# Constant scales for an LSTM's recurrent weights, rounded to 16 bits part by part, in place of scales from their maximum

## The chip, the cores and the metric

The kernel runs on the 8 cores of one Trainium2 chip; each core has 4 of the 32 sequences and all the weights. The metric is the device time in microseconds of the slowest core. Smaller is better. TensorE is the matmul engine, VectorE (DVE in rows), ScalarE (ACT), GpSimd (POOL) and SyncE (SP) are the others; SP issues the DMA transfers.

## What is computed

One LSTM layer with a residual: the input x (32 sequences, 256 steps, 256 features) plus the layer's output. Sizes here: T = D = H = 256.

```python
xW = jnp.einsum('ntd,dg->ntg', x, Wx) + b
def step(carry, xw_t):
    prev_h, prev_c = carry
    a = xw_t + prev_h @ Wh
    i = sigmoid(a[:, :H]);  f = sigmoid(a[:, H:2*H])
    o = sigmoid(a[:, 2*H:3*H]);  g = tanh(a[:, 3*H:])
    next_c = f * prev_c + i * g
    next_h = o * tanh(next_c)
    return (next_h, next_c), next_h
# c0 = 0, h0 = cond_1024
return x + hs
```

Wx and Wh are standard normal numbers divided by 16 (the root of 256), in float32.

## The kernel before

**Tiling.** The 256 steps of a sequence are cut into 16 segments of 16 places. All segments run at once, as 64 columns (16 segments by 4 sequences), with guessed start states; the program then sweeps over the places again, each segment starting from the end of the one before it in the last sweep, until results agree. `PLAN` holds four sweeps: places 8 to 15, then 0 to 15 twice, then 0 to 13, which makes 54 steps, numbered t = 0 to 53. The first 20 are coarse (one 16-bit product per weight), those behind use more parts. Step 0 has no recurrent product, so step 1 is the first that reads Wh. At the end each engine reads a verdict (`leave_if_agreed`): when sweeps agree it ends, otherwise it branches to a general path of 16 more exact steps.

**A step.** On TensorE, `inject` puts the projected input into three PSUM banks through a matmul with a scaled identity (`eye_coarse`, L603), then `recur` adds Wh times the state (L615) for banks IFG0, IFG1 and O. ScalarE takes sigmoid and tanh (L463, L465, L468), VectorE makes c (L808, L813, L818), ScalarE tanh of c (L472), and VectorE the next state, scaled by 2^14 in float16 (`fresh_h`, L767). Behind that each engine does its share of the projection of x, tile by tile, spread over steps 2 to 20 by `STEP_PRODUCTS`.

**Ahead of step 1.** There is no scheduler: each engine runs its program in the order in which it is written, and waits on semaphores. SP issues all loads at the start, in this order: Wx block 0, x places 8 to 15, Wx block 1, bias, identity, four pieces of Wh (block k, part), h0, x places 0 to 7. TensorE runs 8 warm-up matmuls, branches over the general path, runs `WARM_UP` = 20 more, and then the 16 products of `FIRST_PRODUCTS` (8 tiles, each from two blocks k, L534): tile numbers are regions of gates, and a tile is complete when its k = 1 product is. ScalarE rounds x block 1 and half of Wx block 1, then takes the gates of step 0 straight from the tiles (L439) and copies the tiles to `xw_coarse` in SBUF (L434); VectorE shares these copies (L732). Copies are split in pieces FEW (the first 4 places) and REST_OF_HALF.

**The scale.** float16 needs Wh scaled. VectorE takes the largest magnitude of each of the four pieces (L884) and of the four results (L902), keeps its power of two (L904), TensorE turns the column of 128 into a row (L692), VectorE takes the largest (L908), TensorE sends it to all partitions (L695), and VectorE works out `w_scale`, `full_scale`, `w_unscale` and `un_scale` (L912 to L918). Only then come the scaled identity `eye_coarse` (L921) and the rounded weights `wh_hi`, by VectorE (L922, L923) and ScalarE (L513). Between these stand bridges of 3 and 8 warm-up matmuls. GpSimd makes the low part of Wx (`wx_lo`, L401), rounds half of x (L406), and splits h0 (L410 to L418).

## Time and profile before

| what | us |
|---|---|
| median of 3 runs | 159.48 (159.06 to 159.84) |
| the profiled execution | 158.38 |
| its span on core 4, one of the two slowest | 156.6 |
| spans of the eight cores | 153.9, 156.0, 155.6, 156.0, 156.6, 156.3, 154.3, 156.6 |
| VectorE busy, core 4 | 110.8 |
| ScalarE busy, core 4 | 91.1 |
| GpSimd busy, core 4 | 16.9 |

The span runs from a core's first to its last instruction; the execution's time also has what lies around it, 1.8 us here. Times in views are microseconds from the span's start. Busy times count instructions that compute; matmuls are pipelined, so their ends are modelled. A bracket behind a row gives the idle time of the engine ahead of it and what ended it.

### The profile page before, as it was taken

The page shows a single profiled execution, that of the slowest core. Times are in us where ns is not written, and L with a number is a line of the kernel's source. Part 1 is how long each engine was busy: PE and PEld are TensorE (multiplying, and loading weights), DVE is VectorE, ACT ScalarE, POOL GpSimd, SP SyncE. Part 2 cuts the span into 40 slices and gives each one's busy share as a digit, 9 for nine tenths or more (in the row PEclk, how much of TensorE's full clock was granted, in tenths as well). Part 3 has the DMA queues.
Part 4 walks back from the last instruction along what each step waited for, and adds up shares of the span by engine and source line. Part 5 has one row for each costly group of instructions (what it writes and reads, how often), then busy time and mean ns, then how long its engine had stood idle before and what let it go on. Part 6 is the DMA issues. An engine that isn't in the chain of part 4 may idle for free.

```text
span 156.6 us, 6281 instructions; the slowest of 8 cores (153.9 to 156.6 us)
## 1 busy us (share of the span) xinstructions
PE 144.8 (92%) x2454; PEld 121.5 (78%) x2454; DVE 110.8 (71%) x563; ACT 91.1 (58%) x434; POOL 16.9 (11%) x33
## 2 busy tenths in 40 slices
PE   6269978989999999999999999999999999999992
PEld 2025634657878777789899999999999999999981
DVE  1139678999899887775876676576667767776686
ACT  3020768777877867765746555565565554554542
POOL 6056150000000000000000000000012122121120
PEclk9969999999999999999999999999999999999998
DMA  3899300000000000000000000000000102002010
GB/s 65 158 271 205 141 0 6 2 0 4 0 4 2 0 4 0 4 2 4 0 6 4 0 4 4 0 4 8 0 4 4 57 0 72 6 0 73 4 67 19
DMA packets 2340, 4.74 MB, mean 30 GB/s; under 512 B 512, under 2 KB 896, under 8 KB 2304
## 3 DMA queue, kind: packets, MB, share of 16 engines
q1 hardware_dynamic: 2304, 4.27, 10.4%
q8 instruction: 21, 0.34, 1.0%
q14 instruction: 15, 0.12, 0.3%
HBM read 3.22 MB, written 1.05 MB: 27 GB/s over the span
## 4 chain that ended last, share of the span: by engine, by line
PE 84%; DVE 8%; issue 5%; ACT 2%; DVEq 0%
PE psum L615 38%; PE psum L603 20%; PE psum L534 18%; PE psum L527 7%; DVE xw_coarse L732 2%; PE psum L558 1%; DVE prod L813 1%; DVE prod L808 1%; ACT sig_if L463 1%; ACT tanh_c L472 1%; DVE x_lo L737 1%; DVE c L818 1%; DVE h_hat L767 1%; DVE ones L725 0%; PE psum L708 0%
## 5 line engine op out<-in xcount | busy, mean ns | idle before, releaser
L615 PE MATMUL psum<-h_hat,wh_hi 128*128 128x64 f16 x848 | 53.7, 193 | 1.0 <-DVE h_hat L767 1.0
L463 ACT ACTIVATE sig_if<-psum 128x128 f32<-128x128 f32 x106 | 29.8, 281 | 32.1 <-PE psum L615 31.9
L615 PEld LDWEIGHTS psum<-h_hat,wh_hi 128*128 128x128 f16 x848 | 38.9, 97 | 2.3 <-DVE h_hat L767 1.8
L615 PE MATMUL psum<-h_hat,wh_lo 128*128 128x64 f16 x544 | 40.1, 192 | 0.0
L808 DVE TENSOR_TENSOR prod<-sig_if,c 128x64 f32<-128x64 f32 x104 | 23.2, 223 | 22.7 <-ACT sig_if L463 22.7
L603 PE MATMUL psum<-xw_hi,eye_scaled 128*128 128x192 f32 (+1 forms) x102 | 32.9, 324 | 0.7 <-ACT tanh_g L465 0.7
L472 ACT ACTIVATE tanh_c<-c 128x64 f32<-128x64 f32 x104 | 20.9, 248 | 16.4 <-DVE c L818 16.4
L615 PEld LDWEIGHTS psum<-h_hat,wh_lo 128*128 128x128 f16 x544 | 29.3, 97 | 0.0
L603 PE MATMUL psum<-xw_lo,eye_scaled 128*128 128x192 f32 (+1 forms) x102 | 27.8, 273 | 0.0
L465 ACT ACTIVATE tanh_g<-psum 128x64 f32<-128x64 f32 x106 | 24.4, 230 | 0.0
L813 DVE TENSOR_TENSOR prod<-sig_if,tanh_g 128x64 f32<-128x64 f32 x106 | 23.1, 218 | 0.0
L615 PE MATMUL psum<-delta,wh_hi 128*128 128x64 f16 x528 | 22.5, 193 | 0.0
L534 PE MATMUL psum<-x_hi,wx_hi 128*128 128x512 f32 x64 | 20.6, 422 | 0.3 <-DVE x_hi L851 0.3
L384 POOL TENSOR_TENSOR y_sb<-h_f,x_sb 128x128 f32<-128x128 f32 x16 | 7.3, 454 | 121.9 <-DVE h_f L762 121.9
L603 PEld LDWEIGHTS psum<-xw_hi,eye_scaled 128*128 128x128 f32 x102 | 19.4, 190 | 1.0 <-ACT tanh_g L465 0.6
L615 PEld LDWEIGHTS psum<-delta,wh_hi 128*128 128x128 f16 x528 | 18.7, 97 | 1.4
L603 PEld LDWEIGHTS psum<-xw_lo,eye_scaled 128*128 128x128 f32 x102 | 19.6, 192 | 0.0
L527 PE MATMUL psum<-ones 128*128 128x512 bf16 x42 | 13.1, 471 | 5.8 <-issue 4.2
L818 DVE TENSOR_TENSOR c<-prod 128x64 f32<-128x64 f32 x104 | 18.4, 218 | 0.0
L762 DVE TENSOR_TENSOR h_f<-sig_o,tanh_c 128x64 f32<-128x64 f32 x68 | 12.6, 225 | 6.2 <-ACT tanh_c L472 6.2
L468 ACT ACTIVATE sig_o<-psum 128x128 f32<-128x128 f32 x53 | 16.4, 309 | 0.0
L527 PEld LDWEIGHTS psum<-ones 128*128 128x128 bf16 x42 | 4.4, 115 | 12.9 <-issue 8.9
(84 smaller groups left out, 169.2 us busy)
## 6 DMA issues: line engine op xcount, KB each, us to landing
wx_raw<-Wx SPq DMA_DIRECT2D x2, 512.0 KB, 8.0
x_sb<-x SPq DMA_DIRECT2D x2, 512.0 KB, 8.8
wh_raw<-Wh SPq DMA_DIRECT2D x4, 256.0 KB, 8.9
...
bias_sb<-bias SPq DMA_DIRECT2D x1, 4.0 KB, 8.1
```

Of the source, the lines that this page charges most:

```text
L463: nc.scalar.activation(sig_if[:, m].rearrange("p f c -> p (f c)"), gate_psum(s, m)[:, 0:2 * COLS], ACT.Sigmoid, scale=unscale).then_inc(s_ ...
L465: nc.scalar.activation(tanh_g[:, m], gate_psum(s, m)[:, 2 * COLS:3 * COLS], ACT.Tanh, scale=unscale).then_inc(s_tanh_g[m], 1)
L468: nc.scalar.activation(sig_o[:].rearrange("p m c -> p (m c)"), gate_psum(s, BLOCKS)[:, 0:2 * COLS], ACT.Sigmoid, scale=unscale).then_inc(s ...
L472: nc.scalar.activation(tanh_c[:, m], own(c_of(s), m), ACT.Tanh).then_inc(s_tanh_c[m], 1)
L527: nc.tensor.matmul(psum[:, 0], ones[:, 0:P], ones[:, :], start=True, stop=True, skip_group_check=True)
L534: return nc.tensor.matmul(to, weights[:, k, r], inputs[:, k, places(half)], start=start, stop=False, skip_group_check=True)
L603: nc.tensor.matmul(gate_psum(s, bank)[:, 0:len(regions) * COLS], eye_part[:, :], part[:, s.place, regions[0]:regions[-1] + 1].rearrange("p ...
L615: done = nc.tensor.matmul(gate_psum(s, bank)[:, at * COLS:(at + 1) * COLS], weights[:, k, r], state[:, k, first:first + COLS], start=False ...
L762: nc.vector.tensor_tensor(h_f32[s.sweep % 2][:, s.place, m], sig_o[:, m], tanh_c[:, m], ALU.mult).then_inc(s_h[m], 1)
L808: nc.vector.tensor_tensor(prod[:, m, F], sig_if[:, m, F], c_from[:, m, state], ALU.mult).then_inc(s_prod[m], 1)
L813: nc.vector.tensor_tensor(prod[:, m, I], sig_if[:, m, I], tanh_g[:, m], ALU.mult).then_inc(s_prod[m], 1)
L818: nc.vector.tensor_tensor(own(c_of(s), m), prod[:, m, I], prod[:, m, F], ALU.add).then_inc(s_c[m], 1)
```

## The change

The scale of Wh becomes the constant 2^13 (`W_SCALE`), and that of the injected projection 2^27 (`FULL_SCALE`). What depended on the maximum now needs no wait for it:

- VectorE scales and rounds a quarter of Wh as soon as it has landed (`scale_wh`); block 1's parts come behind the first state, and ScalarE takes the two regions of gate o of block 1. TensorE waits for each part where step 1 first reads it.
- `eye_coarse` is made when the identity has landed. h0 is split on GpSimd ahead of its rounding of x.
- ScalarE rounds both blocks of x (places 8 to 15), VectorE makes x_lo ahead of its cast of Wx block 1.
- The maxima of the four pieces stay: two ahead of step 1, two in steps 19 and 20 (`WMAX_AT`). They are compared with 4 (`W_LIMIT`), and the flags join the final count of the verdict as four more columns. With a larger weight the general path runs; it now works out scales from the maximum and redoes the projection of place 0.
- `WARM_UP` goes from 20 to 3, the bridges ahead of step 1 from 3 + 8 to 13 in one piece behind the copy of tile 0, and the first products run over all tiles of block 0, then of block 1.

The diff, without the general path:

```diff
-WARM_UP = 20
-BRIDGE = (3, 8)
+WARM_UP = 3
+BRIDGE = (3, 13)
...
+W_SCALE = 2.0 ** 13
+W_LIMIT = 4.0
+FULL_SCALE = W_SCALE * H_SCALE
...
+WMAX_AT = (19, 20)
...
-FIRST_PRODUCTS = [(0, tile) for tile in range(5)] + [(1, 0), (1, 1), (1, 2), (0, 5), (1, 3), (0, 6), (1, 4), (0, 7), (1, 5), (1, 6), (1, 7)]
+FIRST_PRODUCTS = [(k, tile) for k in range(BLOCKS) for tile in range(REGIONS)]
...
+            pool.wait_ge(s_small, 16)
+            nc.gpsimd.tensor_scalar(h0_scaled[:, :], h0_sb[:, :], 1.0 / W_SCALE, None, ALU.mult).then_inc(s_h0, 1)
+            pool.wait_ge(s_h0, 1)
+            nc.gpsimd.tensor_copy(h0_parts[:, 0], h0_scaled[:, :]).then_inc(s_h0, 1)
             pool.wait_ge(s_x[0], 16)
             nc.gpsimd.tensor_copy(x_hi[:, 1, places(0)], x_sb[:, places(0), 1]).then_inc(s_xhi[0][1], 1)
-
-            pool.wait_ge(s_small, 16)
-            pool.wait_ge(s_scale, 5)
-            nc.gpsimd.tensor_scalar(h0_scaled[:, :], h0_sb[:, :], w_unscale[:, 0:1], None, ALU.mult).then_inc(s_h0, 1)
...
             act.wait_ge(s_x[1], 16)
-            nc.scalar.activation(x_hi[:, 1, places(1)], x_sb[:, places(1), 1], ACT.Copy).then_inc(s_xhi[1][1], 1)
+            for k in range(BLOCKS):
+                nc.scalar.activation(x_hi[:, k, places(1)], x_sb[:, places(1), k], ACT.Copy).then_inc(s_xhi[1][k], 1)
...
-            act.wait_ge(s_scale, 3)
-            nc.scalar.activation(wh_hi[:, 1, CUT_BY_DVE:], wh_raw[:, 1, CUT_BY_DVE:], ACT.Copy, scale=w_scale[:, 0:1]).then_inc(s_whi["act"], 1)
+            act.wait_ge(s_wh[1][1], 16)
+            nc.scalar.activation(wh_hi[:, 1, R_O[0]:], wh_raw[:, 1, R_O[0]:], ACT.Copy, scale=W_SCALE).then_inc(s_whi["act"], 1)
...
                     pe.wait_ge(s_hi[0], t)
+                    if t == 1:
+                        pe.wait_ge(s_whi["dve"], 2)
                     recur(s, IFG0, 0)
                     pe.wait_ge(s_hi[1], t)
+                    if t == 1:
+                        pe.wait_ge(s_whi["dve"], 3)
                     recur(s, IFG0, 1).then_inc(s_ifg[0], 1)
                     recur(s, IFG1, 0)
+                    if t == 1:
+                        pe.wait_ge(s_whi["dve"], 4)
                     recur(s, IFG1, 1).then_inc(s_ifg[1], 1)
                     recur(s, O, 0)
+                    if t == 1:
+                        pe.wait_ge(s_whi["act"], 1)
...
-            coarse_copied(pe, (0, TOP_BANK), WHOLE)
-            keep_warm(BRIDGE[0])
-            pe.wait_ge(s_eye_in, 16)
-            pe.wait_ge(s_wmax, W_PIECES + 3)
...
+            coarse_copied(pe, (0,), WHOLE)
             keep_warm(BRIDGE[1])
             pe.wait_ge(s_eye_coarse, 1)
             inject(MAIN[1])
             pe.wait_ge(s_zero, 5)
-            pe.wait_ge(s_whi["dve"], BLOCKS)
-            pe.wait_ge(s_whi["act"], 1)
...
+                    if s.sweep == LAST_SWEEP and s.place == 0:
+                        dve.wait_ge(s_wmax, W_PIECES)
+                        nc.vector.tensor_scalar(small[:, DELTA_CHUNKS:], w_max_of[:, 0:W_PIECES], W_LIMIT, float(VIEWS), ALU.is_le, ALU.mult).then_inc(s_check, 1)
...
+                    if t in WMAX_AT:
+                        largest(1, WMAX_AT.index(t))
...
-            dve.wait_ge(s_x[1], 16)
-            nc.vector.tensor_copy(x_hi[:, 0, places(1)], x_sb[:, places(1), 0]).then_inc(s_xhi[1][0], 1)
+            rest_x(1, 0)
+            rest_x(1, 1)
             dve.wait_ge(s_wx[1], 16)
             nc.vector.tensor_copy(wx_hi[:, 1, gate_blocks(0)], wx_raw[:, 1, gate_blocks(0)]).then_inc(s_wxhi["dve"], 1)
...
+            dve.wait_ge(s_eye_in, 16)
+            nc.vector.tensor_scalar(eye_coarse[:, :], eye_sb[:, :], FULL_SCALE, None, ALU.mult).then_inc(s_eye_coarse, 1)
+
+            def scale_wh(k, part, regions):
+                dve.wait_ge(s_wh[k][part], 16)
+                nc.vector.tensor_scalar(wh_hi[:, k, regions], wh_raw[:, k, regions], W_SCALE, None, ALU.mult).then_inc(s_whi["dve"], 1)
...
```

VectorE ahead of step 1, before, behind the maxima (`top_pow2` and `w_pow2` are the largest power of two, `w_max_of` holds the maxima of pieces, `c` and `h_hat` the states of step 0):

```order
L891 TENSOR_TENSOR c<-sig_if,tanh_g 128x64 [waits tanh_g1_ready,sig_if1_ready]
L908 TENSOR_REDUCE top_pow2<-psum 1x1 [waits row_powers_in_one_row]
L732 TENSOR_SCALAR xw_coarse<-psum,bias_sb 128x4x64 [waits coarse_projection_in_psum,bias_loaded]
L912 COPY w_pow2<-psum 128x1 [waits largest_power_in_all_rows]
L913 RECIPROCAL w_inv<-psum 128x1
L915 TENSOR_SCALAR w_scale<-w_inv 128x1 [waits scale_steps]
L916 TENSOR_SCALAR full_scale<-w_inv 128x1
L917 TENSOR_SCALAR w_unscale<-w_pow2 128x1
L918 TENSOR_SCALAR un_scale<-w_pow2 128x1
L921 TENSOR_SCALAR eye_coarse<-eye_sb,full_scale 128x128 [waits scale_steps,eye_loaded]
L922 TENSOR_SCALAR wh_hi<-wh_raw,w_scale 128x1024
L923 TENSOR_SCALAR wh_hi<-wh_raw,w_scale 128x256
```

The same place in the change (here and below the line numbers are those of the changed file; 965 is `scale_wh`, 909 a maximum):

```order
L965 TENSOR_SCALAR wh_hi<-wh_raw 128x512 [waits wh00_loaded]
L971 TENSOR_TENSOR c<-sig_if,tanh_g 128x64 [waits tanh_g0_ready,sig_if0_ready,states_zeroed]
L909 TENSOR_REDUCE w_max_of<-wh_raw 128x1 [waits wh00_loaded]
L965 TENSOR_SCALAR wh_hi<-wh_raw 128x512 [waits wh01_loaded]
L971 TENSOR_TENSOR c<-sig_if,tanh_g 128x64 [waits tanh_g1_ready,sig_if1_ready]
L909 TENSOR_REDUCE w_max_of<-wh_raw 128x1 [waits wh01_loaded]
L767 TENSOR_SCALAR xw_coarse<-psum,bias_sb 128x4x64 [waits coarse_projection_in_psum,bias_loaded]
L767 TENSOR_SCALAR xw_coarse<-psum,bias_sb 128x4x64 [waits coarse_projection_in_psum,sig_o_ready]
L802 SCALAR_TENSOR_TENSOR h_hat<-sig_o,tanh_c 128x64 [waits tanh_c0_ready]
L802 SCALAR_TENSOR_TENSOR h_hat<-sig_o,tanh_c 128x64 [waits tanh_c1_ready]
L965 TENSOR_SCALAR wh_hi<-wh_raw 128x512 [waits wh10_loaded]
L965 TENSOR_SCALAR wh_hi<-wh_raw 128x256 [waits wh11_loaded]
```

The chain of maxima and scales has left the list, two maxima stand between the scalings of block 0, and the copies of tiles and the two `h_hat` now come ahead of the scalings of block 1.

TensorE ahead of step 1, before, behind the first products (`eye_coarse` with `xw_coarse` is the injection, `h_hat` with `wh_hi` the first recurrent product):

```order
L527 MATMUL psum<-ones 128x512 [waits xw_coarse_by_act]
L527 MATMUL psum<-ones 128x512 x2
L692 MATMUL psum<-eye_sb,row_pow2 1x128 [waits w_max_ready,eye_loaded]
L695 MATMUL psum<-top_pow2,ones 128x1 [waits largest_row_power_ready]
L527 MATMUL psum<-ones 128x512 x8
L603 MATMUL psum<-xw_coarse,eye_coarse 128x192 [waits xw_coarse_by_dve,tanh_g0_ready,xw_coarse_by_act,eye_coarse_ready]
L603 MATMUL psum<-xw_coarse,eye_coarse 128x192 [waits tanh_g1_ready]
L603 MATMUL psum<-xw_coarse,eye_coarse 128x128 [waits sig_o_ready]
L615 MATMUL psum<-h_hat,wh_hi 128x64 [waits wh_hi_by_act,h_or_delta0_ready,wh_hi_by_dve,states_zeroed]
L615 MATMUL psum<-h_hat,wh_hi 128x64 x2
L615 MATMUL psum<-h_hat,wh_hi 128x64 [waits h_or_delta1_ready]
```

And in the change, from the warm-up on:

```order
L544 MATMUL psum<-ones 128x512 x3
L551 MATMUL psum<-x_hi,wx_hi 128x512 [waits x_hi10_ready,wx_hi_by_dve] x8
L551 MATMUL psum<-x_hi,wx_hi 128x512 [waits x_hi11_ready,wx_hi_by_act,wx_hi_by_dve] x8
L544 MATMUL psum<-ones 128x512 [waits xw_coarse_by_act]
L544 MATMUL psum<-ones 128x512 x12
L620 MATMUL psum<-xw_coarse,eye_coarse 128x192 [waits xw_coarse_by_dve,tanh_g0_ready,xw_coarse_by_act,eye_coarse_ready]
L620 MATMUL psum<-xw_coarse,eye_coarse 128x192 [waits tanh_g1_ready]
L620 MATMUL psum<-xw_coarse,eye_coarse 128x128 [waits sig_o_ready]
L632 MATMUL psum<-h_hat,wh_hi 128x64 [waits wh_hi_by_dve,h_or_delta0_ready,states_zeroed]
L632 MATMUL psum<-h_hat,wh_hi 128x64 x2
L632 MATMUL psum<-h_hat,wh_hi 128x64 [waits wh_hi_by_dve,h_or_delta1_ready]
L632 MATMUL psum<-h_hat,wh_hi 128x64 x5
```

The two small matmuls of the maximum are gone, the bridges stand in one piece, and the waits for `wh_hi` have moved from the front of the recurrent product into it.

## Rows read from the trace of the kernel before

**Rows 1.** the page, part 1, busy time of the whole span on core 4

```profile
PE 144.8 (92%) x2454; PEld 121.5 (78%) x2454; DVE 110.8 (71%) x563; ACT 91.1 (58%) x434; POOL 16.9 (11%) x33
```

**Rows 2.** span and granted clock of the cores

```profile
core 0: 153.9 us, clock 0.995
...
core 4: 156.6 us, clock 0.987
```

**Rows 3.** timeline, first matmuls of step 1 on cores 0 and 4 (start, us busy)

```profile
20.05 0.38 PE L603 MATMUL psum<-xw_coarse,eye_coarse 128*128 128x192 f16 x3 [0.70 <-DVE xw_coarse L732]
...
22.76 0.38 PE L603 MATMUL psum<-xw_coarse,eye_coarse 128*128 128x192 f16 x3 [0.70 <-DVE xw_coarse L732]
```

**Rows 4.** chain of waits in order of time, core 4 (start, us, what)

```profile
9.37 5.83 PE psum L527 x19
15.21 3.67 PE psum L534 x16
...
23.36 0.29 ACT sig_if L463
```

**Rows 5.** timeline of core 4, VectorE from the first piece of Wh on

```profile
15.11 1.93 DVE L884 TENSOR_REDUCE w_max_of<-wh_raw 128x1 f32<-128x512 f32 x3 [0.31 <-DMA wh_raw<-Wh]
...
17.93 0.23 DVE L891 TENSOR_TENSOR c<-sig_if,tanh_g 128x64 f32<-128x64 f32 x1 [0.89 <-ACT tanh_g L439]
18.07 0.68 DVE L884 TENSOR_REDUCE w_max_of<-wh_raw 128x1 f32<-128x512 f32 x1
...
21.09 0.76 DVE L922 TENSOR_SCALAR wh_hi<-wh_raw,w_scale 128x1024 f16<-128x1024 f32 x1
21.77 0.34 DVE L923 TENSOR_SCALAR wh_hi<-wh_raw,w_scale 128x256 f16<-128x256 f32 x1
...
22.03 0.47 DVE L732 TENSOR_SCALAR xw_coarse<-psum,bias_sb 128x256 f16<-128x256 f32 x1
...
22.43 0.34 DVE L767 SCALAR_TENSOR_TENSOR h_hat<-sig_o,tanh_c 128x64 f16<-128x64 f32 x2
```

**Rows 6.** timeline of core 4, ScalarE: x_hi, first gate, tanh of c, last copies

```profile
9.80 0.63 ACT L491 ACTIVATE x_hi<-x_sb 128x512 fp32r<-128x512 f32 x1 [7.58 <-DMA x_sb<-x]
...
16.69 0.31 ACT L439 ACTIVATE sig_if<-psum,bias_sb 128x64 f32<-128x64 f32 x1 [5.04 <-PE psum L534]
...
20.05 0.41 ACT L508 ACTIVATE tanh_c<-c 128x64 f32<-128x64 f32 x2
...
20.34 0.84 ACT L434 ACTIVATE xw_coarse<-psum,bias_sb 128x256 f16<-128x256 f32 x2
```

**Rows 7.** GpSimd and VectorE at once: tile x_sb and timeline of core 4, timeline of core 2

```profile
L737 DVE TENSOR_TENSOR x_lo<-x_sb,x_hi x4: 683/684/2833, 11.4 to 29.6; 128x512 fp32r<-128x512 f32 x4
...
11.79 2.46 POOL L401 TENSOR_TENSOR wx_lo<-wx_raw,wx_hi 128x1024 fp32r<-128x1024 f32 x1 [1.64 <-ACT wx_hi L493]
...
18.32 0.61 POOL L406 CAST x_hi<-x_sb 128x512 fp32r<-128x512 f32 x1 [4.07 <-DMA x_sb<-x]
...
18.10 0.45 DVE L891 TENSOR_TENSOR c<-sig_if,tanh_g 128x64 f32<-128x64 f32 x1
```

**Rows 8.** TensorE while it warms up, core 4: timeline and windows (span of time, busy, granted clock)

```profile
9.80 0.15 PEld L527 LDWEIGHTS psum<-ones 128*128 128x128 bf16 x1 [0.28 <-issue]
10.22 0.15 PEld L527 LDWEIGHTS psum<-ones 128*128 128x128 bf16 x1 [0.28 <-issue]
...
12.50:13.00 0.50, 0.50 (x4) 0.96 0.75 175
```

**Rows 9.** tile wh_raw on core 4: its transfers, first and last issue

```profile
L366 SPq DMA_DIRECT2D wh_raw<-Wh x4: 432/944/1409, 5.6 to 8.5; - x4
...
DMA to landing us min/median/max: 8.3/8.8/9.4
```

**Rows 10.** timeline of core 4, VectorE at the start of steps 20 and 21

```profile
70.99 0.23 DVE L808 TENSOR_TENSOR prod<-sig_if,c 128x64 f32<-128x64 f32 x1 [0.98 <-ACT sig_if L463]
...
74.59 0.22 DVE L808 TENSOR_TENSOR prod<-sig_if,c 128x64 f32<-128x64 f32 x1 [1.13 <-ACT sig_if L463]
```

More of the change, by code:

```diff
@@ L228, in lstm_residual @@
         agrees = sb("agrees", [P, VIEWS, BLOCKS, COLS], BF16)
-        small = sb("small", [P, DELTA_CHUNKS], BF16)
+        small = sb("small", [P, DELTA_CHUNKS + W_PIECES], BF16)
         ones = sb("ones", [P, BANK], BF16)
@@ L456, in renew, with run @@
                                      scale=H_SCALE).then_inc(s_hat, 1)
-            def run(steps):
+            def run(steps, unscale):
                 for s in steps:
@@ L487, in _ @@
             with general_path(act, "act"):
-                run(REST)
+                act.wait_ge(s_all_scale, 6)
+                act.reg_load(general_unscale, un_scale[0:1, 0:1].bitcast(I32))
+                act.wait_ge(s_redo, 1)
+                for r in range(REGIONS):
+                    nc.scalar.activation(xw_hi[:, 0, r], redo_psum(r), ACT.Identity, bias=bias_sb[:, r:r + 1]).then_inc(s_redo_hi, 1)
+                run(REST, general_unscale)
             act.wait_ge(s_x[1], 16)
-            nc.scalar.activation(x_hi[:, 1, places(1)], x_sb[:, places(1), 1], ACT.Copy).then_inc(s_xhi[1][1], 1)
+            for k in range(BLOCKS):
+                nc.scalar.activation(x_hi[:, k, places(1)], x_sb[:, places(1), k], ACT.Copy).then_inc(s_xhi[1][k], 1)
             act.wait_ge(s_wx[1], 16)
@@ L679, in _ @@
             with general_path(pe, "pe"):
+                pe.wait_ge(s_pow2, 2)
+                nc.tensor.matmul(psum[0:1, TOP_BANK, 0:P], top_half(row_pow2)[:, 0:1], top_half(eye_sb)[:, 0:P], start=True, stop=True,
+                                 skip_group_check=True).then_inc(s_row, 1)
+                pe.wait_ge(s_row_max, 1)
+                nc.tensor.matmul(psum[:, TOP_BANK, P:P + 1], ones[0:1, 0:P], top_half(top_pow2)[:, 0:1], start=True, stop=True,
+                                 skip_group_check=True).then_inc(s_all_max, 1)
+                pe.wait_ge(s_all_scale, 6)
+                pe.wait_ge(s_again, 3)
+                pe.wait_ge(s_h0_again, 2 + PARTS)
+                for r in range(REGIONS):
+                    for k in range(BLOCKS):
+                        for weights, inputs in ((wx_hi, x_hi), (wx_hi, x_lo), (wx_lo, x_hi)):
+                            nc.tensor.matmul(redo_psum(r), weights[:, k, r], inputs[:, k, 0], start=(k == 0 and weights is wx_hi and inputs is x_hi),
+                                             stop=False, skip_group_check=True)
+                        for parts, weights in ((PARTS, wh_hi), (PARTS - 1, wh_lo)):
+                            for part in range(parts):
+                                done = nc.tensor.matmul(redo_psum(r)[:, 0:ROWS], weights[:, k, r], h0_parts[:, part, k * ROWS:(k + 1) * ROWS],
+                                                        start=False, stop=False, skip_group_check=True)
+                done.then_inc(s_redo, 1)
+                pe.wait_ge(s_redo_lo, REGIONS)
                 inject(REST[0])
@@ new lines, in _ @@
+                nc.vector.tensor_tensor(h0_rest[:, :], h0_scaled[:, :], h0_parts[:, 0], ALU.subtract).then_inc(s_h0_again, 1)
+                dve.wait_ge(s_h0_again, 3)
+                nc.vector.tensor_copy(h0_parts[:, 1], h0_rest[:, :]).then_inc(s_h0_again, 1)
+                dve.wait_ge(s_h0_again, 4)
+                nc.vector.tensor_tensor(h0_parts[:, 2], h0_rest[:, :], h0_parts[:, 1], ALU.subtract).then_inc(s_h0_again, 1)
+                dve.wait_ge(s_redo_hi, REGIONS)
+                for r in range(REGIONS):
+                    nc.vector.scalar_tensor_tensor(xw_lo[:, 0, r], redo_psum(r), bias_sb[:, r:r + 1], xw_hi[:, 0, r].bitcast(F32),
+                                                   ALU.add, ALU.subtract).then_inc(s_redo_lo, 1)
@@ L928, in _ @@
             fresh_h(MAIN[0], 1)
+            scale_wh(1, 0, gate_blocks(0))
+            scale_wh(1, 1, slice(gate_blocks(1).start, R_O[0]))
             run(MAIN[1:])
@@ L948, in _ @@
             dve.wait_ge(s_count, 1)
-            nc.vector.tensor_reduce(verdict[:, :], psum[0:1, 0, 0:agrees.shape[2] * agrees.shape[3] + DELTA_CHUNKS], AX_X,
+            nc.vector.tensor_reduce(verdict[:, :], psum[0:1, 0, 0:agrees.shape[2] * agrees.shape[3] + DELTA_CHUNKS + W_PIECES], AX_X,
                                     ALU.min).then_inc(s_verdict, 1)
```

115 lines of the change are left out of this document (58 added, 57 removed).

## The prediction

> **What bounds the kernel now.** I read the busy times first, then the spans of the cores, then the chain of waits and the timeline of the first 24 us of core 4, the core that ended last. TensorE is busy for 144.8 of core 4's 156.6 us [rows 1, 2], so from there on nothing but an earlier start of the recurrence can help much: the change takes no matmul out of a step. That the start is worth its full time can be read by comparing cores, which run the same program but get their data and their instructions at different times. Step 1 (the first injection, the `eye_coarse` matmuls) begins at 20.05 us on core 0 and at 22.76 us on core 4 [rows 3]. Their spans are 153.9 and 156.6 us [rows 2], so what follows takes 133.85 and 133.84 us. The other six cores lie on the same line within 0.1 us. **A microsecond gained ahead of step 1 is a microsecond of the span**, and the price of every edit there can be read on core 4 alone.
>
> What holds step 1 back is seen in the chain: 20 warm-up matmuls (9.37, 5.83 us in the row, the first of them began a little earlier), then the 16 first products, then bridges, the two small matmuls of the maximum and a run of VectorE work, and the first sigmoid of step 1 at 23.36 [rows 4]. Two strands run side by side. TensorE's products start late because of the warm-up, although ScalarE has block 0 of x_hi at 9.80 + 0.63 = 10.43 [rows 6]. VectorE starts on the first piece of Wh at 15.11, having waited for its DMA, but can't scale anything before all four pieces are reduced, merged and sent through TensorE: the first scaling stands at 21.09 [rows 5]. So 6 us pass between the first piece's arrival and its use.
>
> **The change, part by part.**
>
> *Warm-up 20 to 3.* The half clock paces these 512-column matmuls at 10.22 - 9.80 = 0.43 us; the granted clock is 0.96 of full (2.4 GHz) in the stretch from 12.5 on, so it rose at about 12.5 [rows 8]. The three that are left end by 10.5 and products can start at about 10.5, when x_hi is there. At half clock I cost a product like a warm-up, 0.43: 4.7 of them by 12.5, the other 3.3 of block 0 at about 0.25 (15.21 to 18.88 covers the last of 16, 3.67 us [rows 4]), so block 0 ends at 13.3. Block 1 of wx_hi is no hindrance: x_hi's second block ends at 11.1, x_lo takes 0.68, the cast of 512 columns less than the 0.76 of 1024 [rows 5, 7], 12.5 in all. With all of block 0 ahead of block 1 the first gate's tile is complete at 13.6. ScalarE's first gate moves from 16.69 to 13.7, 3.0 us; its run behind that is gapless and unchanged, so tanh of c moves from 20.05 to 17.05 and the last copies end at 21.18 - 3.0 = 18.2 instead of 21.18 [rows 6]. Its share of wh_hi shrinks from 768 to 256 columns, at most 0.5 us, beside VectorE's.
>
> *Bridges.* 3 + 8 around the maximum become 13 in one piece. Products end at 13.3 + 8 x 0.25 = 15.3, and 13 matmuls at half of 0.43 take 2.8: TensorE is free at 18.1. That is just in time, and costs nothing as long as the full clock is there.
>
> *The maximum off the path, constant scales.* VectorE's new list behind the first piece, from 15.11, by distances between starts [rows 5]: a scaling of 1024 columns 21.77 - 21.09 = 0.68 and of 256 columns 22.03 - 21.77 = 0.26, so 0.40 for 512 by the same line; a maximum 1.93 / 3 = 0.64; c 18.07 - 17.93 = 0.14; a copy 22.43 - 22.03 = 0.40; two h_hat 0.34. Scaling, c, maximum, twice: 2 x (0.40 + 0.14 + 0.64) = 2.36, to 17.47. Two copies: 18.27. Two h_hat (they wait for tanh of c at 17.3, which is over): 18.61. Scaling of 512 and 256 columns of block 1: 0.40 + 0.34, to 19.35. The last piece of Wh was issued at 8.5 and landed 8.3 to 9.4 later, 16.8 to 17.9 [rows 9], in time for that. The injection came 0.26 behind the end of copy 6 (22.50 to 22.76), now at 18.55; the first sigmoid came 0.60 behind that [rows 3, 4], 19.15, and the two scalings that now stand between h_hat and the second half of TensorE's work add some 0.25: **19.4 instead of 23.36, 4.0 us earlier**.
>
> *The order on VectorE and GpSimd.* In front of all this VectorE takes x_lo before the cast of wx_hi, `eye_coarse` moves up, and GpSimd's second wx_lo starts when that cast is done, at 12.2 instead of 11.79. One x_lo took 2.83 us instead of 0.68, and it is the one that ran beside GpSimd's wx_lo (11.79, 2.46) [rows 7]. Its new place avoids that, but a scaling that falls before 14.7 will wait instead. On core 4 the first piece arrives later than that, so it costs nothing there; on a core where it lands earlier the list above starts at 14.7 to 15. The Trainium skill, "SBUF — State Buffer", section "SBUF: two separate sides", has VectorE and GpSimd lock one shared port pair for a whole instruction, the loser blocking fully; the long x_lo agrees. *What meets it later:* GpSimd's cast of the second half of x is tied to a DMA and stays near 18.32 to 18.93, now beside VectorE's h_hat and scalings instead of beside its wait. On core 2 a c beside that cast took 0.45 instead of 0.23 [rows 5, 7]. The loss is between 0 and the cast's 0.61; I take 0.3, since only part of it can overlap. The h0 split now has its scale as a constant and moves up by itself; its first reader is in step 2.
>
> *Later work.* Two maxima go into steps 19 and 20. VectorE sat idle for 0.98 and 1.13 us before the sigmoids of the steps that follow [rows 10]; 0.68 fits into each, so nothing. If that cover were gone, 0.68 each. The flag over four columns, four more columns in the final count and its reduction are worth 0.15 us at worst, the whole of a small VectorE instruction, and mostly hidden under TensorE. The general path grows, and isn't entered with these weights.
>
> **Sum.** -4.0 + 0.3 = -3.7 us. The profiled execution took 158.38 us, giving 154.7. The median of the three runs is 159.48, 1.1 above, giving **155.8 us**.
>
> **The rivals.**
>
> *A. TensorE becomes the gate (gain of 2.5).* The clock rises late. On core 4 it rose in the middle of an unbroken warm-up; now there are three matmuls, a gap until x_hi, and products. On cores whose x comes later than TensorE's instructions the gap is longer. If all 16 products run at half clock they end at 10.5 + 16 x 0.43 = 17.4, the bridge at 20.2, and step 1 begins there instead of at 22.76: -2.5, 157.0 us. For it: 17 warm-ups gone. Against: the products themselves keep TensorE busy. The Trainium skill, "TensorE: Matmul & The Clock Gate", section "The HAM clock gate", says that the throttled clock is the default and sustained activity releases it; that is the direction of this rival, and on core 4 the clock did rise under steady matmuls.
>
> *B. Slower than before.* The same mechanism further on: the half clock outlasts the 13 bridges. They then take 13 x 0.43 = 5.6, from 17.4 to 23.0, past 22.76 by 0.2, and steps 1 and 2 start at half rate: the 0.60 from injection to sigmoid [rows 3, 4] doubles in each. 0.2 + 2 x 0.6 = +1.4, 160.9. It decides only once the clock comes back after the twelfth bridge or so, on the slowest core. Nothing in the trace shows so long a half clock.
>
> *C. Hidden by data.* The second half of x, or the last piece of Wh, lands late enough to set the start: x by 22 us instead of 18.3, or Wh by 21. The four pieces of Wh took 8.3 to 9.4 us each [rows 9], and one would have to take over 12. About 159.3, no change.
>
> *D. The change doesn't do what it says.* The verdict sends the kernel to the general path, which redoes 16 steps: 53 steps take 133.85 us now, 2.5 each, so some 40 us more, about 196. The weights would have to exceed 4, while they are standard normal over 16.
>
> *E. More than forecast.* No collision with GpSimd and a core whose pieces of Wh are early: the list starts at 14.8 and ends at 19.0, -4.3 to -4.6 and 155.0.
>
> **How the numbers follow.** Forecast 0.64, E 0.12, A 0.17, C 0.03, B and D 0.04. The range goes from 154.6, E less 0.4, to 157.4, A plus 0.4, as the three runs lie 0.4 about their median; it leaves out C, B and D. About 0.5% (0.8 us) is what a measurement of this kernel can tell from no change. Forecast, E and A are all faster by more: 0.93; same 0.03, slower 0.04.
>
> **What would show it.** Right: first product at 10.5 and the first gate near 13.7 on a core like core 4; no idle over 0.2 us on VectorE between the first scaling and h_hat; the first sigmoid of step 1 at 19.2 to 19.9; span less start of step 1 still near 133.9, if the start is counted on a sigmoid; steps 19 to 21 as long as before. Wrong: bridges that end after VectorE's copy of tile 6 (A, B); a wait for Wh or x in front of VectorE after 17 us (C); a scaling or h_hat of over 0.5 us beside GpSimd (the collision mis-sized); steps 1 to 5 longer than before, so that the start's gain isn't kept.

## The result, and the profile after

The changed kernel takes 155.14 us (median of four runs), the kernel before 159.31 beside it. One of the four runs, at 166.08, was in a slow state, with a granted clock of 0.83 on two cores, and runs like it are left out of every comparison and mean here and below. The other three lie between 154.97 and 155.23. The ratio is 0.973, with a 95% interval of 0.970 to 0.977: 4.2 us faster. The forecast was 155.8 with a range of 154.6 to 157.4.

| | before | after |
|---|---|---|
| the profiled execution | 158.38 | 155.05 |
| its span, slowest core | 156.6 | 153.2 |
| spans of all cores | 153.9 to 156.6 | 151.0 to 153.2 |
| first sigmoid of step 1, slowest core profiled | 23.36 | 19.77 |

Of the spans the lowest and the highest are, in the view of cores:

```profile
core 2: 151.0 us, clock 0.989
...
core 5: 153.2 us, clock 0.986
```

The chain of waits of core 5, the slowest (start, us, what), answers to [rows 4]:

```profile
4.56 9.03 DMA eye_sb<-eye
...
13.62 1.44 DVE eye_coarse L960
...
15.74 0.41 DVE wh_hi L965
...
16.29 0.36 DVE w_max_of L909
...
17.36 0.59 DVE w_max_of L909
17.95 0.80 DVE xw_coarse L767 x2
...
18.99 0.38 PE psum L620 x3
...
19.77 0.29 ACT sig_if L476
```

No warm-up and no step of the scale's computation is in it any more; of the maxima the two of block 0 still are, between the scalings. It starts at a DMA, goes through VectorE's `eye_coarse` and its list, and reaches the first sigmoid at 19.77 instead of 23.36. That is 3.6 us, and the spans differ by 3.4. The timeline of core 5 shows what stands beside it (start, us busy); it answers to [rows 5, 6, 7]:

```profile
10.48 4.91 PE L551 MATMUL psum<-x_hi,wx_hi 128*128 128x512 f32 x16
...
13.34 2.40 POOL L416 TENSOR_TENSOR wx_lo<-wx_raw,wx_hi 128x1024 fp32r<-128x1024 f32 x1 [3.22 <-ACT wx_hi L512]
13.62 2.21 DVE L960 TENSOR_SCALAR eye_coarse<-eye_sb 128x128 bf16<-128x128 f32 x1 [0.63 <-DMA eye_sb<-eye]
13.87 0.32 ACT L452 ACTIVATE sig_if<-psum,bias_sb 128x64 f32<-128x64 f32 x1 [0.67 <-PE psum L551]
...
15.74 0.41 DVE L965 TENSOR_SCALAR wh_hi<-wh_raw 128x512 f16<-128x512 f32 x1
...
17.55 0.82 ACT L447 ACTIVATE xw_coarse<-psum,bias_sb 128x256 f16<-128x256 f32 x2
17.87 0.86 DVE L767 TENSOR_SCALAR xw_coarse<-psum,bias_sb 128x256 f16<-128x256 f32 x2
...
18.93 0.61 DVE L965 TENSOR_SCALAR wh_hi<-wh_raw 128x512 f16<-128x512 f32 x2
...
18.99 0.38 PE L620 MATMUL psum<-xw_coarse,eye_coarse 128*128 128x192 f16 x3 [0.79 <-DVE xw_coarse L767]
...
19.91 0.61 POOL L425 CAST x_hi<-x_sb 128x512 fp32r<-128x512 f32 x1
...
20.08 0.52 DVE L843 TENSOR_TENSOR prod<-sig_if,c 128x64 f32<-128x64 f32 x1 [0.54 <-ACT sig_if L476]
```

The products start at 10.48 and the first gate at 13.87. VectorE's first scaling of Wh stands at 15.74, right behind the 2.21 us in which `eye_coarse`, a quarter of a microsecond of work, sat beside GpSimd's `wx_lo` (13.34 to 15.74). VectorE's copies end at 18.73 and the injection comes 0.26 later, its last scaling ends at 19.54 and the sigmoid comes 0.23 later. GpSimd's cast at 19.91 then holds the first product of step 1 for 0.52 instead of 0.22.

Core 7 looks different; its timeline, TensorE, ScalarE (L447) and VectorE (L965, L767):

```profile
10.41 5.42 PE L551 MATMUL psum<-x_hi,wx_hi 128*128 128x512 f32 x16 [0.80 <-ACT x_hi L510]
...
12.37 2.29 DVE L965 TENSOR_SCALAR wh_hi<-wh_raw 128x512 f16<-128x512 f32 x1 [0.31 <-DMA wh_raw<-Wh]
...
15.67 2.98 PE L544 MATMUL psum<-ones 128*128 128x512 bf16 x13
...
17.38 0.86 DVE L767 TENSOR_SCALAR xw_coarse<-psum,bias_sb 128x256 f16<-128x256 f32 x2
...
17.90 0.91 ACT L447 ACTIVATE xw_coarse<-psum,bias_sb 128x256 f16<-128x256 f32 x2
...
18.91 0.38 PE L620 MATMUL psum<-xw_coarse,eye_coarse 128*128 128x192 f16 x3 [0.26 <-ACT xw_coarse L447]
```

VectorE was done with its copies at 18.24. ScalarE's last copy ended at 18.81 and the injection came 0.10 behind it; the bridge ended at 18.65. On this core ScalarE's strand is the last one. So it was on cores 0, 2, 3 and 6 too, while cores 1, 4 and 5 end on VectorE's copy. The three strands are within 0.75 us of one another on every core. On the five cores of ScalarE the injection comes 4.55 to 4.57 us behind the first gate (14.34 and 18.91 here), so there the products, which give the first gate, set the start. GpSimd's `wx_lo` blocked VectorE here too, but in the first scaling of Wh: 2.29 us instead of 0.41, and 1.41 and 2.65 on cores 0 and 6. It cost nothing on them, as VectorE then still had to wait for the gates, by 0.92 us on core 7.

Steps 20 and 21, where the two late maxima ended up, in the timeline of core 5; they answer to [rows 10]:

```profile
67.57 0.23 DVE L843 TENSOR_TENSOR prod<-sig_if,c 128x64 f32<-128x64 f32 x1 [0.38 <-ACT sig_if L476]
...
71.18 0.23 DVE L843 TENSOR_TENSOR prod<-sig_if,c 128x64 f32<-128x64 f32 x1 [0.54 <-ACT sig_if L476]
```

The idle time has shrunk from 0.98 and 1.13 us to 0.38 and 0.54, by 0.6 each, and hasn't gone.

### The profile page after: what moved, and what is told of

Read it like the earlier page. It is cut to its first block, busy times and chain, and to the rows that moved or that the text cites. A ratio compares the mean times of both kernels' runs of the same rounds, so it can differ in the third digit from the quotient of the medians.

```text
span 153.2 us, 6237 instructions; the slowest of 8 cores (151.0 to 153.2 us)
## 1 busy us (share of the span) xinstructions
PE 141.6 (92%) x2437; PEld 120.2 (78%) x2437; DVE 109.1 (71%) x556; ACT 91.2 (59%) x435; POOL 16.5 (11%) x33
## 4 chain that ended last, share of the span: by engine, by line
PE 77%; DVE 9%; DMA 6%; issue 3%; SPq 2%; ACT 2%; DVEq 0%
PE psum L632 39%; PE psum L620 21%; PE psum L551 16%; DMA eye_sb<-eye 6%; DVE xw_coarse L767 2%; PE psum L575 1%; DVE prod L848 1%; SPq L376 1%; DVE prod L843 1%; DVE eye_coarse L960 1%; ACT sig_if L476 1%; ACT tanh_c L485 1%; DVE x_lo L772 1%; DVE c L853 1%; DVE h_hat L802 1%
## 5 line engine op out<-in xcount | busy, mean ns | idle before, releaser
L551 PE MATMUL psum<-x_hi,wx_hi 128*128 128x512 f32 x64 | 21.4, 436 | 0.4 <-DVE x_hi L889 0.3
L620 PEld LDWEIGHTS psum<-xw_hi,eye_scaled 128*128 128x128 f32 x102 | 19.4, 190 | 1.0 <-ACT tanh_g L478 0.6
L544 PE MATMUL psum<-ones 128*128 128x512 bf16 x27 | 8.8, 481 | 5.5 <-issue 3.8
L551 PEld LDWEIGHTS psum<-x_hi,wx_hi 128*128 128x128 f32 x64 | 11.2, 199 | 2.8 <-issue 1.0
```

The lines of the kernel that those rows point to most:

```text
L544: nc.tensor.matmul(psum[:, 0], ones[:, 0:P], ones[:, :], start=True, stop=True, skip_group_check=True)
L551: return nc.tensor.matmul(to, weights[:, k, r], inputs[:, k, places(half)], start=start, stop=False, skip_group_check=True)
L620: nc.tensor.matmul(gate_psum(s, bank)[:, 0:len(regions) * COLS], eye_part[:, :], part[:, s.place, regions[0]:regions[-1] + 1].rearrange("p ...
```

## The experiments

All times are medians, and ratios are against the kernel before, run beside them on the same chip. The slowest of eight cores depends on which core got its data and its clock late, so I also give the mean of the eight spans over all runs of a kernel: 152.49 for the changed one (6 runs). The experiments ran in four series, 1 to 4, 5 to 8, 9 and 10, and 11, in which the kernel before had a mean span of 156.15, 155.99, 155.90 and 155.90; differences across series are that much less certain. From run to run the mean scatters by 0.08 to 0.36 (standard deviation).

**1. The warm-up alone.** The kernel before with one number changed.

```diff
-WARM_UP = 20
+WARM_UP = 3
```

> The kernel before with 3 warm-ups in place of 20 and nothing else. Theory (two strands side by side, both must shrink): products start near 10.5, but VectorE's four maxima still begin at 15 us and the scale chain behind them is as long, so only about 1.1 us is gained: 158.2 where before is 159.3, ratio 0.993. Rival 1 (the warm-up held everything): 3.5 to 4 us, ratio 0.976. Rival 2 (the scales held everything): ratio 1.000.

158.59 us, ratio 0.995 (0.992 to 0.998), mean span 155.41. On its core 3, in the timeline:

```profile
10.35 6.06 PE L534 MATMUL psum<-x_hi,wx_hi 128*128 128x512 f32 x16 [0.69 <-DVE x_hi L876]
...
14.59 1.86 DVE L884 TENSOR_REDUCE w_max_of<-wh_raw 128x1 f32<-128x512 f32 x3
...
18.40 1.90 PE L527 MATMUL psum<-ones 128*128 128x512 bf16 x8
...
19.32 0.76 DVE L922 TENSOR_SCALAR wh_hi<-wh_raw,w_scale 128x1024 f16<-128x1024 f32 x1
...
21.00 0.38 PE L603 MATMUL psum<-xw_coarse,eye_coarse 128*128 128x192 f16 x3 [0.70 <-DVE xw_coarse L732]
```

The products start at 10.35, the first three maxima still at 14.59, and the scaling is at 19.32: TensorE's head start is spent waiting. The theory of two strands holds, with 0.7 to 0.9 us instead of 1.1. A part of what is missing is the clock. On cores 1, 4 and 7, the three with the longest spans, TensorE stood idle after its early products (3.71 us on core 4 ahead of the small matmul at 19.00), and the granted clock then fell to 0.50, from 20 to 23 us on cores 1 and 4 and from 22 to 25 on core 7. The 8 bridges took 3.33 us on core 1 and 3.51 on core 4 instead of 1.90:

```profile
19.70 3.51 PE L527 MATMUL psum<-ones 128*128 128x512 bf16 x8
```

The injection came 0.5 and 0.8 us later than the usual 0.26 behind VectorE's copies. In the changed kernel the bridge follows the products at once, and in its trace the clock doesn't fall there on any core.

**2. The scales alone.** The changed kernel with the old warm-up, order and bridge.

```diff
-WARM_UP = 3
-BRIDGE = (3, 13)
+WARM_UP = 20
+BRIDGE = (3, 8)
...
-FIRST_PRODUCTS = [(k, tile) for k in range(BLOCKS) for tile in range(REGIONS)]
+FIRST_PRODUCTS = [(0, tile) for tile in range(5)] + [(1, 0), (1, 1), (1, 2), (0, 5), (1, 3), (0, 6), (1, 4), (0, 7), (1, 5), (1, 6), (1, 7)]
```

> The changed kernel with the old 20 warm-ups, the old order of the first products and the old bridge of 8: the scales' part alone. Theory (two strands): the products start at 13.7 to 14.9 as before, ScalarE's copies of the tiles end at 21.2 and the first sigmoid of step 1 comes near 22.0 on a core like core 4: 1.3 us gained, ratio 0.992. Rival 1 (the warm-up held everything): ratio 1.000. Rival 2 (the scales held everything): 4 us, ratio 0.975.

157.59 us, ratio 0.990 (0.987 to 0.993), mean span 154.12. On its core 0:

```profile
12.98 1.78 DVE L965 TENSOR_SCALAR wh_hi<-wh_raw 128x512 f16<-128x512 f32 x1 [1.04 <-DMA wh_raw<-Wh]
...
14.38 4.00 PE L551 MATMUL psum<-x_hi,wx_hi 128*128 128x512 f32 x16
...
19.85 0.84 ACT L447 ACTIVATE xw_coarse<-psum,bias_sb 128x256 f16<-128x256 f32 x2
...
20.80 0.38 PE L620 MATMUL psum<-xw_coarse,eye_coarse 128*128 128x192 f16 x3 [0.67 <-ACT xw_coarse L447]
```

The first scaling is at 12.98, but the products begin at 14.38, and the injection follows ScalarE's last copy (19.85 + 0.84 = 20.69) by 0.1, as on seven of the eight cores. The gain is 1.9 us of time where 1.3 was expected. Alone the two halves give 0.7 and 2.0 us of mean span (156.15 less 155.41 and less 154.12 is 0.74 and 2.03); together they give 3.5 (155.99 less 152.49). **Neither rival holds; each half uncovers the strand that the other one shortens.** The new product order and the bridge in one piece are in neither of the two, so how much of the 0.7 us between the sum and the whole is theirs isn't shown.

**3. GpSimd's second wx_lo left out.** This kernel leaves the low part of block 1 of Wx zero, so one correction term of the projection is missing.

```diff
+            nc.gpsimd.memset(wx_lo[:, 1].bitcast(I32), 0).then_inc(s_wxlo, 1)
...
-            for k in range(BLOCKS):
-                rest_wx(k)
+            rest_wx(0)
...
-                    pe.wait_ge(s_wxlo, k + 1)
+                    pe.wait_ge(s_wxlo, BLOCKS)
```

> The changed kernel without GpSimd's second wx_lo (the low part of block 1 of Wx is zero, so the projection lacks one correction term). Theory (GpSimd's instruction locks VectorE out): eye_coarse takes 0.22 us on every core instead of up to 2.2, the first scaling of Wh starts when its piece lands, and VectorE's last scaling ahead of step 1 ends up to 1 us earlier where it was late; but TensorE's bridges then set the start, so the span falls by only 0.2 to 0.5 us against the changed kernel: 154.8, ratio 0.971. Rival (no lock, eye_coarse was long for another reason): eye_coarse stays long on some cores and the time stays at 155.1.

154.99 us, ratio 0.972 (0.969 to 0.975), mean span 152.52. `eye_coarse` takes 0.21 to 0.23 us on all eight cores, where it took 1.32 to 2.25 on four cores of the changed kernel, and the first scaling of Wh takes 0.41 to 0.43 us, where it took 1.41 to 2.65 on three others. The lock is real. But nothing came of it, as core 2 shows:

```profile
10.46 6.56 PE L551 MATMUL psum<-x_hi,wx_hi 128*128 128x512 f32 x16 [1.06 <-ACT x_hi L510]
...
12.30 0.23 DVE L960 TENSOR_SCALAR eye_coarse<-eye_sb 128x128 bf16<-128x128 f32 x1
12.90 0.43 DVE L965 TENSOR_SCALAR wh_hi<-wh_raw 128x512 f16<-128x512 f32 x1 [0.37 <-DMA wh_raw<-Wh]
...
16.85 2.98 PE L544 MATMUL psum<-ones 128*128 128x512 bf16 x13
...
18.48 0.84 ACT L447 ACTIVATE xw_coarse<-psum,bias_sb 128x256 f16<-128x256 f32 x2
...
19.67 0.38 PE L620 MATMUL psum<-xw_coarse,eye_coarse 128*128 128x192 f16 x3
```

VectorE scales at 12.90 and then waits for the gates, since the 16 products took 6.56 us, most of them at half clock. ScalarE's last copy ends at 19.32, the bridge behind the late products at 19.83 (a modelled end), and the injection comes at 19.67. Here TensorE is the gate; on six other cores the injection comes 0.10 or 0.11 us behind ScalarE's last copy. What VectorE no longer loses was not what the start waited for in this trace.

**4. The late maxima in steps 2 and 3.**

```diff
-WMAX_AT = (19, 20)
+WMAX_AT = (2, 3)
```

> The changed kernel with the two late maxima in steps 2 and 3 instead of 19 and 20. Theory (steps 1 to 5 are bound by VectorE's chain, from step 6 on TensorE is): each maximum costs its 0.64 us there, +1.3 us, 156.4, ratio 0.981. Rival (VectorE has as much slack in steps 2 and 3 as in 19 and 20): 155.1, ratio 0.973.

156.37 us, ratio 0.982 (0.978 to 0.985), mean span 153.81, 1.3 above the changed kernel's of the next series. Within the traces the price can be read without that comparison: from the first sigmoid of step 1 to the end it is 134.3 to 134.5 us on the eight cores, and 133.2 to 133.6 in the changed kernel, some 1.1 more, nearly what two maxima last. VectorE, core 7:

```profile
24.97 0.68 DVE L909 TENSOR_REDUCE w_max_of<-wh_raw 128x1 f32<-128x512 f32 x1
...
25.57 0.21 DVE L843 TENSOR_TENSOR prod<-sig_if,c 128x64 f32<-128x64 f32 x1
```

The product of the next step starts 0.6 behind the start of the maximum, without idle time ahead of either, and so it does behind the second one (28.20 and 28.79). In steps 19 and 20 the same work costs nothing that can be seen.

**5. The changed kernel again** (no edit), as the measure of the next three.

> The changed kernel itself once more, as the measure for the three beside it: 155.1 us, ratio 0.973.

155.50 us, ratio 0.974 (0.971 to 0.978), mean span 152.49. In this trace four cores wait for ScalarE's last copy and one for VectorE's, but cores 1, 2 and 6 for TensorE's bridge behind late products: the injection comes 0.35, 0.14 and 0.34 us behind ScalarE's last copy, not 0.10, and 0.16 or 0.17 ahead of the bridge's modelled end. So in the same kernel each of the three strands is the last one on some core.

**6. Nine bridges.** My reading of the first trace was that TensorE's bridge held the injection on five cores.

```diff
-BRIDGE = (3, 13)
+BRIDGE = (3, 9)
```

> The changed kernel with 9 bridge matmuls in place of 13. In its trace the injection of step 1 came about 0.7 us behind the start of h_hat on five cores, where TensorE was still in its bridge, and 0.34 on the other three. Theory (the bridge ends last on five cores, VectorE or ScalarE on the three slowest): all cores then show 0.34, up to 0.4 us earlier on the five, while the slowest core gains little: 154.9, ratio 0.972. Rival 1 (the bridge is what sets the slowest core): 0.85 us gained at full clock, 154.3, ratio 0.967. Rival 2 (13 were needed to hold the clock): the granted clock falls in steps 1 to 3 and the time rises by over 0.5 us.

155.65 us, ratio 0.979 (0.975 to 0.983), mean span 152.54: no gain, and the injection did not move nearer to h_hat. **The reading was wrong for the first trace.** Core 3:

```profile
14.04 2.12 PE L544 MATMUL psum<-ones 128*128 128x512 bf16 x9
...
16.24 0.90 ACT L447 ACTIVATE xw_coarse<-psum,bias_sb 128x256 f16<-128x256 f32 x2
...
17.24 0.38 PE L620 MATMUL psum<-xw_coarse,eye_coarse 128*128 128x192 f16 x3 [1.08 <-ACT xw_coarse L447]
```

The bridge is over at 16.16 and TensorE idle for 1.08 us; ScalarE's last copy ends at 17.14, the injection comes at 17.24. The 13 bridges had ended together with that copy and looked like the cause. Where the bridge is the cause, as on three cores in 5, it costs 0.25 us over ScalarE's copy at most, under 0.1 in the mean of eight cores. The clock did not fall for want of the four either: the granted clock is 1.00 from 16 to 25 us and the nine matmuls take 2.12 us on all eight cores.

**7. All maxima late.**

```diff
-WMAX_AT = (19, 20)
+WMAX_AT = (19, 20, 23, 24)
...
-                        largest(1, WMAX_AT.index(t))
+                        largest(*divmod(WMAX_AT.index(t), 2))
...
-            largest(0, 0)
...
-            largest(0, 1)
```

> The changed kernel with the two maxima of block 0 moved from between the scalings to steps 19, 20, 23 and 24 with the others. Theory (three strands of nearly the same length: VectorE's list, ScalarE's copies, TensorE's bridge): VectorE's list gets 1.28 us shorter, but the other two then set the injection, so 0.2 us at most: 154.9, ratio 0.972. Rival (VectorE's list alone sets the start): 1.2 us, 153.9, ratio 0.965.

155.28 us, ratio 0.973 (0.971 to 0.976), mean span 152.35, 0.14 below: within the scatter, and far from 1.2. VectorE's copies now end 1.25 to 1.65 us ahead of the injection on every core, and the injection still comes 0.10 behind ScalarE's last copy on six of them (on the other two the bridge is last). VectorE's list isn't the sole gate.

**8. Nine bridges, late maxima and the old order of the first products together.**

```diff
-BRIDGE = (3, 13)
-WMAX_AT = (19, 20)
-FIRST_PRODUCTS = [(k, tile) for k in range(BLOCKS) for tile in range(REGIONS)]
+BRIDGE = (3, 9)
+WMAX_AT = (19, 20, 23, 24)
+FIRST_PRODUCTS = [(0, tile) for tile in range(5)] + [(1, 0), (1, 1), (1, 2), (0, 5), (1, 3), (0, 6), (1, 4), (0, 7), (1, 5), (1, 6), (1, 7)]
```

> The changed kernel with 9 bridges, all maxima late, and the old order of the first products (tile 0 complete after 6 products instead of 9). Theory (three strands, each now shorter: ScalarE's by the three products ahead, 0.75 us at full and 1.3 at half clock): 0.8 us, 154.3, ratio 0.968. Rival (one strand alone sets the start): as much as the best of the single edits and no more.

155.27 us, ratio 0.973 (0.971 to 0.976), mean span 152.10. The mean fell by 0.4, half of what I expected, and the time by no more than its interval. Core 3:

```profile
10.39 5.33 PE L551 MATMUL psum<-x_hi,wx_hi 128*128 128x512 f32 x16 [0.54 <-ACT x_hi L510]
...
18.13 0.38 PE L620 MATMUL psum<-xw_coarse,eye_coarse 128*128 128x192 f16 x3 [0.46 <-issue]
```

The products end at 15.72 and the injection comes 2.41 us later, and it is 2.40 or 2.41 on all eight cores. The first gate is 2.6 to 3.1 us behind the first product on seven of them instead of up to 4.3, but the last tile then sets when ScalarE's last copy can be made, and the old order doesn't bring that one forward.

**9. The same, with a copy moved from ScalarE to VectorE.**

```diff
-            cut_coarse(7, FEW)
...
             copy_coarse(6, FEW)
+            copy_coarse(7, FEW)
```

> The kernel with 9 bridges, late maxima and the old product order, and the last copy ahead of step 1 (tile 7, first four places) moved from ScalarE to VectorE, in front of h_hat. Nine bridges alone gained nothing, and in all traces so far the injection follows the end of ScalarE's last copy by about 0.1 us on most cores. New theory (ScalarE's strand, from tile 0 through the gates to its last copy, sets the injection): the copy's 0.42 us go, the mean of the core spans falls from 152.1 by 0.2 to 0.4 and the time is 154.9, ratio 0.971. Rival (TensorE's bridges or VectorE's list set it): 0 or slower by 0.4, since VectorE's list grows, ratio 0.974 to 0.976.

155.25 us, ratio 0.977 (0.973 to 0.982), mean span 152.18. Nothing gained in the mean or the time. But the trace doesn't bear out the rival for TensorE: on six cores the injection still comes 0.10 us behind ScalarE's last copy, and now 2.04 or 2.05 us behind the end of the products instead of 2.41, so the strand did get 0.36 shorter there. The bridge ends, by its modelled end, within 0.02 us of that copy on seven cores; but where the bridge was the last strand in other runs, the injection came 0.16 us ahead of that end, and here it comes 0.09 or 0.10 behind it. A part was lost again on VectorE, whose list grew: two cores wait for its copies, and on four cores the first sigmoid comes 0.78 to 0.99 us behind the injection, where 0.6 is usual, and 0.22 to 0.24 behind VectorE's last scaling. In the mean of the eight cores of the two profiled executions the products end alike (15.56 in 8, 15.57 here), the injection comes 0.16 us earlier and the first sigmoid 0.09, and what follows takes 0.13 longer; why it does isn't shown.

**10. Eight warm-ups, and none.** Both are the changed kernel with one number.

```diff
-WARM_UP = 3
+WARM_UP = 8
```

> The changed kernel with 8 warm-ups in place of 3. New theory (the strand from the first product through ScalarE sets the start): on cores where TensorE's instructions arrive late the products start up to 2.0 us later, of which up to 1.1 come back since more of them then run at full clock; the mean of the core spans rises from 152.5 by 0.5 to 1.2, time 156.0, ratio 0.979. Rival (VectorE's list sets it): at most 0.3 us, 155.5.

```diff
-WARM_UP = 3
+WARM_UP = 0
```

> The changed kernel without warm-ups behind the branch. New theory: the products wait for x_hi at 10.4 either way, and only the clock can differ: where the three warm-ups kept TensorE busy it may come back later, 0 to 0.5 us more, 155.4, ratio 0.975. Rival (the three are still in the way): 0.3 us less, 154.8.

Eight: 155.64 us, ratio 0.977 (0.972 to 0.982), mean span 152.48, the changed kernel's own. I had expected 0.5 to 1.2 more, so this part of the theory failed: on core 1 the products started at 11.24 and took 4.72 us, where with three they started at 9.83 and took 6.77 on the same core of the run in 5. In the mean of the eight cores they started 0.8 us later than there (10.62 and 9.82), and the first gate came 0.1 earlier (13.97 and 14.07): the products that started later ran less of their time at the pace of the half clock. The rival isn't borne out for that: the injection follows ScalarE's last copy by 0.10 us on six cores. None: 155.86 us, ratio 0.980 (0.976 to 0.984), mean span 152.53. The mean is that of the changed kernel, and the time, for which 155.4 was expected, is 0.4 above that in 5 with overlapping intervals, so a loss isn't shown. On its core 3:

```profile
10.71 6.69 PE L551 MATMUL psum<-x_hi,wx_hi 128*128 128x512 f32 x16 [5.67 <-ACT x_hi L510]
...
17.24 2.98 PE L544 MATMUL psum<-ones 128*128 128x512 bf16 x13
...
18.87 0.84 ACT L447 ACTIVATE xw_coarse<-psum,bias_sb 128x256 f16<-128x256 f32 x2
...
20.06 0.38 PE L620 MATMUL psum<-xw_coarse,eye_coarse 128*128 128x192 f16 x3
```

All 16 products ran at the pace of the half clock (6.69 us; 16 x 0.43 is 6.9), the bridge ended at 20.22 by its modelled end, behind ScalarE's copy (19.71): the injection at 20.06 waited for TensorE itself, as on cores 2 and 4 of this run.

**11. GpSimd's wx_lo in 8 pieces,** on top of 9.

```diff
-                nc.gpsimd.tensor_tensor(wx_lo[:, k], wx_raw[:, k], wx_hi[:, k].bitcast(F32), ALU.subtract).then_inc(s_wxlo, 1)
+                pieces = 8 if k else 1
+                each = REGIONS // pieces
+                for n in range(pieces):
+                    r = slice(n * each, (n + 1) * each)
+                    done = nc.gpsimd.tensor_tensor(wx_lo[:, k, r], wx_raw[:, k, r], wx_hi[:, k, r].bitcast(F32), ALU.subtract)
+                done.then_inc(s_wxlo, 1)
```

> The kernel with all edits of the last one (9 bridges, late maxima, old order, tile 7 copied by VectorE) and GpSimd's second wx_lo cut into 8 pieces of 128 columns. Theory (VectorE is locked out for the whole of one GpSimd instruction, up to 2.4 us, and on the cores where this meets late weights VectorE's list is the last strand): eye_coarse falls from up to 2.2 us to under 0.7 on every core, its successor starts when its data land, and the slowest core gains 0.3 us against the kernel before it in the row: 154.9, ratio 0.972. Rival 1 (the port goes back to GpSimd between its pieces at once): eye_coarse stays over 1.5 us long on some cores, time unchanged. Rival 2 (the lock never mattered, since ScalarE's strand ends last everywhere): shorter eye_coarse, unchanged time of 155.25.

154.88 us, ratio 0.972 (0.970 to 0.975), mean span 151.97. Core 4:

```profile
13.50 0.23 DVE L964 TENSOR_SCALAR eye_coarse<-eye_sb 128x128 bf16<-128x128 f32 x1
...
13.83 4.78 PE L555 MATMUL psum<-x_hi,wx_hi 128*128 128x512 f32 x11 [1.07 <-DVE wx_hi L962]
13.88 3.73 POOL L420 TENSOR_TENSOR wx_lo<-wx_raw,wx_hi 128x128 fp32r<-128x128 f32 x8 [3.71 <-ACT wx_hi L517]
13.93 0.69 DVE L969 TENSOR_SCALAR wh_hi<-wh_raw 128x512 f16<-128x512 f32 x1 [0.20 <-DMA wh_raw<-Wh]
```

`eye_coarse` takes 0.22 to 0.38 us on all cores, and a scaling of 512 columns beside the pieces 0.69 instead of 0.41: VectorE waits for a piece and not for the whole. The pieces take 3.73 us in all instead of 2.40. This is the fastest version that I have, by 0.5 us of mean span against the changed kernel, but its interval and that of the changed kernel overlap; I don't claim it as faster. Against the kernel of 9, on which it is built, the mean fell by 0.2, no more than the scatter, and the time by 0.4 with overlapping intervals. So rival 1 is out, but whether the shorter lock is worth anything in time, against rival 2, isn't shown. The same core shows what is left: Wx block 1 came late, the 11 last products could only start at 13.83, and took 4.78 us.

## Why the prediction was right, point by point

- **The sum, 3.7 us, and the 1.1 added to it.** Between the two profiled executions the gain was 3.3 us (158.38 to 155.05), 0.4 less than forecast; between medians it was 4.2, and 4.0 in experiment 5. I had carried over that the profiled execution of the kernel before lay 1.1 under its median. That of the changed kernel lies 0.1 under it. So 155.8 missed 155.14 by 0.7, and the two errors, 0.4 too much gain and 1.0 too much added, have opposite signs: that they partly cancel is luck.
- **The start is worth its full time.** Held. From the first sigmoid of step 1 to the end it was 133.2 us before (156.6 less 23.36) and 133.4 after (153.2 less 19.77).
- **Products at 10.5, first gate at 13.7.** Held on core 5: 10.48 and 13.87. On cores whose clock stayed low longer the gate came up to 4.3 us behind the first product, not 3.2.
- **VectorE's list, 4.24 us from first scaling to last.** It took 3.80 (15.74 to 19.54), as each term was a little shorter (a scaling of 512 columns 0.34 from start to start, not 0.40), but began at 15.74 and not at 15.11: the second wx_lo started at 13.34, since Wx block 1 landed late on that core, and blocked it. The step foresaw the block and put it at 14.7 to 15 at the latest. First sigmoid forecast at 19.4 without a collision, seen at 19.77.
- **Which strand sets the start.** This step missed in part. I took VectorE's list as the gate and put ScalarE's copies (18.2) and TensorE's bridge (18.1) beside it as just in time. On five of eight cores ScalarE's last copy was the gate, and experiments 6, 7 and 9 show that shortening one strand alone gives 0 to 0.14 us of mean span, and 8 that all three together give 0.4. The size came out right because the strands are of nearly one length, not because there is one. Of the signs, no idle over 0.2 us between the first scaling and h_hat held on cores 4 and 5 but not on the six others, where VectorE waited for the gates, and a scaling of over 0.5 us beside GpSimd, a sign of a mis-sized collision, did show on cores 0, 6 and 7 (1.41 to 2.65), where it fell into that wait.
- **GpSimd's cast, 0.3 us.** The cast held one VectorE instruction of core 5 for 0.30 longer (0.52 for 0.22), in step 1 and not on h_hat. It did so on core 2 too (0.55), and what follows the first sigmoid is longest on these two, 133.4 and 133.6 us, where five others have 133.2: 0.2 to 0.4 us, near the 0.3, though core 7 has 133.4 without it.
- **Maxima in steps 19 and 20 free.** Held: idle time took them, and experiment 4 prices them at 1.1 to 1.3 us where there is none.
- **Rival A** (low clock, TensorE as gate) did occur on single cores, three of eight in experiment 5, and in full on core 3 of experiment 10: the bridge ended at 20.22 and step 1 began at 20.06, where the rival had 20.2 and the forecast 18.55. TensorE itself added only 0.35 us behind ScalarE's copy; the rest came through the gates, as the slow products gave the first one at 15.00 and not at 13.7. It missed as a forecast of the time, as on most cores the products took less than 6.9 us (4.91 to 6.12 in the first trace), and as its 157.0 has the 1.1 in it too.

What stays open: why the time of the slowest core follows the mean of the cores so loosely (0.5 us of mean gave 0.3 to 0.6 of time). When data land and when the clock rises differ from run to run, and so does the slowest core; I could hold none of them still, so a cause isn't shown.
